# Products of constants on TensorE at the start, between score slots and ahead of the last slots, in an attention and expert kernel; the query operand loaded first

## The chip, the cores and the metric

The kernel runs on one core of a Trainium2 chip. Its time is the device time of one execution in microseconds (us), the median over several runs. The profile is of one execution; its times are counted from that execution's first instruction.

## The reference

One transformer layer on x of 8 batches x 512 tokens x 128 features, float32, with layer norms after both halves.

- Attention: q = x Wq and k = x Wk are turned by rotary tables; 16 head pairs of size 4 (8 key groups), two causal softmaxes per head on the same v, `attn = attn1 - lambda * attn2`, an RMS norm per head, the product with Wo, then `x1 = layernorm(x + attn)`.
- Experts: `route = softmax(x1 @ router_w + router_b)`; each token goes to the expert with the greatest chance (8 experts), `y = (silu(a) * g) @ w2` with `a, g = split(x1 @ w1)`, times that chance, then `layernorm(x1 + y)`.

## The kernel before

**Attention** is cut into 32 "supers" (8 batches x 4, `NS`). A loop over 34 phases (`PHASES = NS + LAG`, `LAG` = 2) overlaps them: in phase g TensorE makes the natural scores of super g (keys along the free dimension, so that VectorE can take row maxima, line 1327), the turned scores of super g - 2 (line 665), whose exponentials ScalarE takes (line 909), and the products with v of super g - 2 (`pv`, line 712, in float32). Phases 0 and 1 have natural scores alone. Phases 32 and 33 (g >= NS) have turned scores and products with v alone. A phase has nine slots t = 0 to 8 (`NC`), each with two score tiles u = 2t and 2t + 1 of 128 x 512. A score tile begins with a mask product (line 628) and is filled by two or four small products with 24 rows (line 646, natural) or 27 rows (line 665, turned). Natural scores go round a ring of three PSUM banks (`nat_b`), turned ones round four (`st_b`), and `pv` adds into one bank (`pv_b`). `nat_wait` makes TensorE wait until VectorE has emptied the bank that comes round again; `rings()` numbers all users of both rings (lines 178 to 206). Other work sits in fixed slots by hand: `uses(g, t)` gives the projections of the next batch's q and k (slots 6 and 8 of a batch's fourth phase before, 2 and 6 of the third), of v, the transposes, Wo, the router and the ranks. `pv` steps 0 to 4 stand in slots 3, 5, 6, 7, 8, and steps 5 to 7 in slots 0 and 1 of the next phase.

**The start** (lines 535 to 555, 790 to 811, 999 to 1020). SyncE loads x (transposed) of batch 0, ScalarE's queue loads the weights and tables; VectorE makes the four rotary products `xr`; TensorE projects q, k (lines 720 and 723, into banks 0 and 1) and v (line 730). ScalarE and VectorE split q and k each into three bfloat16 terms (`part` and `first_rest`). These are written to memory as 12 pieces of 128 KB (six for q from SyncE's queue, line 503; six for k from ScalarE's queue, line 980, which stand among ScalarE's own instructions), and read back by SyncE as operands `kd` and `qd` (line 513), k first. Between the writes and these reads SyncE's queue has the load of batch 1's x (line 552). TensorE's first score waits for both operands of super 0, for the mask table and for v.

**The experts.** Tokens are sorted by expert through memory (POOL's indirect DMA, line 1162; padding by SyncE) and worked on in 23 slots of 256 rows (the last ones partly 128), in three groups that become known one after the other; the last group starts at slot 7 (`FIRST[2]`). TensorE's order is written out by hand: `turn_x(j)` (line 825, transposes of the slot's rows), `hidden(j)` (line 838, eight products 128x128 by 128x256 in float32), `down(j)` (line 851). The attention tail of batch 7 and the router stand between the slots 0 to 6. The rows of slot 7 can be read only when batch 7 is sorted. The last stretch of TensorE's order before the loop over the last group is `hidden(6)`, `down(5)`, `turn_x(7)`.

Of the kernel before, what the change touches and what calls it, by code (L numbers as in the profile page):

```python
# [17 lines left out]
B, T, E = 8, 512, 128  # L18
# [159 lines left out]
def rings():  # L178

    nat, st, nat_out, st_out = {}, {}, 0, 0  # L180
    nat_at, st_at = [], []
    for g in range(PHASES):
        for t in range(NC):
            if g < NS:
                for u in (2 * t, 2 * t + 1):
                    nat["max", g, u] = len(nat_at)
                    nat_out += 1
                    nat_at.append(nat_out)
            if 0 <= g - LAG < NS:
                for u in (2 * t, 2 * t + 1):  # L190
                    st["exp", g - LAG, u] = len(st_at)
                    st_out += 1
                    st_at.append(st_out)
            for name, n in uses(g, t):
                if name in FOR_DVE:
                    nat[name, n] = len(nat_at)
                    nat_out += 1
                    nat_at.append(nat_out)
                else:
                    st[name, n] = len(st_at)  # L200
                    st_out += 4 if name == "v" else 1
                    st_at.append(st_out)
    return nat, st, nat_at, st_at


NAT_NO, ST_NO, NAT_OUT, ST_OUT = rings()
NAT_RING, ST_RING = 3, 4


def build(nc, xT, x, wq, wv, wo, lam, rms, router_w, router_b, w12, c_rope, c_sign, c_ident, c_mask, c_tri, c_iota,  # L210
          c_rows, c_pad, out):
    with ExitStack() as ctx:
# [286 lines left out]
        def write_parts(eng, bn, a):  # L499

            for term, part in TERMS_OF[a]:
                wait(eng, s_split[a], 4 * bn + PART_DONE[part])
                eng.dma_start(qk_parts[bn, a, :, :, term].rearrange("f x d w t -> (f x) (d w) t"),
                              parts[:, a, part, :]).then_inc(s_written[a], 16)
# [17 lines left out]
        @block.sync  # L522
        def _(sp):
            def max_out(s):
                wait(sp, s_sfree, ST_OUT[ST_NO["turn_max", s]])
                for j in range(2):
                    sp.dma_start(max_rows[s, :, :, :, j].rearrange("r k v q l -> (r k v) q l"),
                                 mturn[:, L * j:L * j + L]).then_inc(s_mw, 16)

            def max_in(s):  # L530
                wait(sp, s_mw, 32 * (s + 1))
                for r in range(2):
                    lo = group_of(s, r) + KROWS
                    sp.dma_start(qd[lo:lo + MAXROWS, s % 2].rearrange("p v j t -> p (v j t)"),
                                 max_rows[s, r].rearrange("k v j q l -> k (v j q l)")).then_inc(s_mrow[s % SUPER], 16)

            sp.dma_start(xt_s[:, :], xT[:, 0]).then_inc(s_xt, 16)

            def operands(s):

                b, q = s // SUPER, s % SUPER
                if s >= SUPER:
                    wait(sp, s_st, ST_NO["exp", s - SUPER, NU - 1] + 1)
                for a, dst, done in ((1, kd, s_kd), (0, qd, s_qd)):
                    wait(sp, s_written[a], STORED * (b + 1))
                    load_rows(sp, dst, s, a, done[q])

            sp.wait_ge(s_xr, 4)
            sp.dma_start(bits[:, :, :], c_mask).then_inc(s_bits, 16)
            write_parts(sp, 0, 0)  # L550
            sp.wait_ge(s_first, 3)
            sp.dma_start(xt_s[:, :], xT[:, 1]).then_inc(s_xt, 16)
            sp.wait_ge(s_kminus, 1)
            operands(0)
            for g in range(PHASES):
                if g == 2:

                    sp.dma_start(x_sorted[NX * REGION:SORTED_ROWS, :], c_pad).then_inc(s_spare, 16)
                if g + 1 < NS:
                    operands(g + 1)  # L560
                if 0 <= g - 1 < NS:
                    max_out(g - 1)
                    max_in(g - 1)
                for a in range(2):
                    if batch_of(g, a - 3):
                        write_parts(sp, batch_of(g, a - 3), a)
                b = batch_of(g, -2)
                if b and b + 1 < B:

                    wait(sp, s_sfree, ST_OUT[ST_NO["v", b]])  # L570
                    sp.dma_start(xt_s[:, :], xT[:, b + 1]).then_inc(s_xt, 16)
                for b in range(B - 1):
                    if g == SUPER * b + (CHAIN_SHORT if b == B - 2 else CHAIN)["wo"][0] + 1:

                        emptied(sp, "wo", b)
                        sp.dma_start(xn[:, :, :], x[(b + 1) * T:(b + 2) * T, :].rearrange("(i p) d -> p i d", p=P))\
                            .then_inc(s_xn, 16)

            def weights(j):

                if j in FIRST:
                    sp.wait_ge(s_es, FIRST.index(j) + 1)
                wait(sp, s_y, j - RING + 1)
                c = COLUMN[j]
                row = sp.value_load(es_i[0:1, c:c + 1], min_val=0, max_val=(NX - 1) * P)
                sp.dma_start(wbuf[:, j % RING, :], w12[bass.ds(row, P), :]).then_inc(s_wg[j % RING], 16)

            for j in range(RING):
                weights(j)
            wait(sp, s_st, ST_NO["k2", B - 1] + 1)  # L590
            for j in range(NSLOT):
                if j == RING:
                    sp.wait_ge(s_pad, 1)
                    sp.wait_ge(s_spare, 16)
                    for e in range(NX):
                        row = sp.value_load(pad_i[0:1, e:e + 1], min_val=0, max_val=SORTED_ROWS - PAD)
                        sp.dma_start(x_sorted[bass.ds(row, PAD), :], c_pad).then_inc(s_padded, 16)
                if j >= RING:
                    weights(j)
                if j in FIRST:  # L600
                    i = FIRST.index(j)
                    if i == 2:
                        wait(sp, s_padded, 16 * NX)
                    wait(sp, s_base, i + 1)
                    wait(sp, s_scat[i], 16 * NI * (1 if i else GROUP_BATCH[0] + 1))

                if j >= RING:
                    wait(sp, s_ln, ln_before(j - RING) + 1 + WIDE[j - RING])
                c = COLUMN[j]
                row = sp.value_load(base_i[0:1, c:c + 1], min_val=0, max_val=SORTED_ROWS - SLOT)  # L610
                sp.dma_start(xs[:, j % RING, 0:WIDE[j], :], x_sorted[bass.ds(row, P * WIDE[j]), :]
                             .rearrange("(a p) d -> p a d", p=P)).then_inc(s_xs[j % RING], 16)
            for par in range(2):
                sp.wait_ge(s_outs[par], outs_before(NSLOT, par))
# [3 lines left out]
        def _(pe):  # L618
# [114 lines left out]
            def use(name, n):  # L733
# [53 lines left out]
                    m = project("qk".index(name[0]), bk, HALF[len(name) - 1])  # L787
                m.then_inc(done, 1)

            pe.wait_ge(s_wq, 16)  # L790
            pe.wait_ge(s_sign, 2 + 16)
            pe.wait_ge(s_xr, 4)
# [1 line left out]
                project(a, banks[a], slice(0, T)).then_inc(s_first, 1)  # L794
            pe.wait_ge(s_wv, 16)
            project_v(banks[4]).then_inc(s_first, 1)
            pe.wait_ge(s_bits, 16)
            pe.wait_ge(s_vaug, 4)
            for a in range(2):
# [2 lines left out]
            for g in range(PHASES):  # L802
                for t in range(NC):
                    for u in (2 * t, 2 * t + 1):
                        scores(g, u)
                    for name, n in uses(g, t):
                        use(name, n)
                    if 0 <= g - LAG < NS:
                        for step in PV_AT.get(t, []):
                            pv(g - LAG, step)  # L810
                    if 0 <= g - LAG - 1 < NS:
                        for step in PV_TAIL_AT.get(t, []):
                            pv(g - LAG - 1, step)
# [69 lines left out]
            hidden(6)  # L883
            down(5)
            turn_x(7)
            for j in range(FIRST[2], NSLOT):
                hidden(j)
                if j + 1 < NSLOT:
                    turn_x(j + 1)
                down(j - 1)  # L890
# [4 lines left out]
        def _(act):  # L895
# [77 lines left out]
            part(0, 0)  # L973
            part(0, 1)
            part(1, 0)
            for term, of in TERMS_OF[1]:
                if term == 1:
                    part(1, 1)
                wait(act, s_split[1], PART_DONE[of])
                act.dma_start(qk_parts[0, 1, :, :, term].rearrange("f x d w t -> (f x) (d w) t"), parts[:, 1, of, :])\  # L980
                    .then_inc(s_written[1], 16)
            act.wait_ge(s_first, 3)
            act.wait_ge(s_vzero, 3)
            take_v(banks[4], 0, s_vaug)
# [745 lines left out]
```

## Time and profile before

| | |
|---|---|
| median of 3 runs | 674.54 us |
| lowest and highest | 666.22 and 679.51 us |
| the profiled execution, its own time | 673.9 us |
| its span, first to last instruction | 672.1 us |
| TensorE busy / VectorE / ScalarE / GpSimd | 594.5 / 517.1 / 426.1 / 311.6 us |
| mean granted TensorE clock | 0.921 |

PE is TensorE, DVE is VectorE, ACT is ScalarE, POOL is GpSimd, SP is SyncE; SPq and ACTq are the DMA issues in their queues. The granted clock is a share of full speed: 1.00 is 2.4 GHz, 0.50 is 1.2 GHz. Small products on separate parts of the array run together, so a PE that is busy all the time need not be at its peak.

### The profile page before, as it was taken

Reading aid. Unit: us, or ns where it says so; the run is one execution under the profiler, and the core shown is the slowest. Engines: PE = TensorE matmul, PEld = TensorE weight load, DVE = VectorE, ACT = ScalarE, POOL = GpSimd, SP = SyncE. Lnnn points to the kernel's source line nnn. Section 1 sums busy time; section 2 is a strip of 40 time slices with the busy share of each in tenths; the row PEclk is TensorE's granted clock in tenths of the full one; section 3 lists DMA queues with packets and bytes.
Section 4 is the critical chain, followed back from the end, with each engine's and each line's share of the span. In section 5 each row is a group of like instructions: output and inputs, shape, how many; then the busy total and the mean of one; then the engine's idle time right before and its main releaser. Section 6 shows DMA issues by size and latency. Waiting matters only on the chain.

```text
span 672.1 us, 29739 instructions
## 1 busy us (share of the span) xinstructions
PE 594.5 (88%) x12409; PEld 330.7 (49%) x12409; DVE 517.1 (77%) x1285; ACT 426.1 (63%) x896; POOL 311.6 (46%) x509
## 2 busy tenths in 40 slices
PE   3299999999988999999899899989998798699983
PEld 0144444444443544444344445434444488599982
DVE  2277799998995999798689969988974498656663
ACT  1103688888975887786689768867886535244442
POOL 3222033462855266464528654530635205636674
PEclk9655799999997999997899999998988899899997
DMA  3513313312421241142133113311105543636580
GB/s 123 165 47 101 91 32 88 95 44 70 106 63 44 78 110 32 46 108 76 46 83 102 53 44 79 94 42 33 46 7 202 173 153 125 196 129 194 190 270 20
DMA packets 44486, 63.86 MB, mean 95 GB/s; under 512 B 13440, under 2 KB 35584, under 8 KB 44080
## 3 DMA queue, kind: packets, MB, share of 16 engines
q1 hardware_dynamic: 38816, 54.38, 27.8%
q0 software_dynamic: 2272, 4.69, 2.0%
q10 hardware_dynamic: 3264, 2.89, 1.4%
q8 instruction: 98, 1.61, 1.0%
q14 instruction: 36, 0.29, 0.1%
HBM read 43.88 MB, written 21.65 MB: 98 GB/s over the span
## 4 chain that ended last, share of the span: by engine, by line
PE 60%; DVE 24%; issue 7%; POOL 3%; DMA 2%; ACT 2%; ACTq 0%; SPq 0%; POOLq 0%; DVEq 0%
PE bank L712 16%; DVE mr L1327 14%; PE bank L646 9%; PE bank L628 9%; PE bank L838 7%; PE bank L720 3%; PE bank L851 3%; PE bank L749 2%; PE bank L665 2%; PE bank L723 2%; PE bank L759 1%; POOL out_dram L1204 1%; DVE rl L1313 1%; PE bank L730 1%; DMA rope<-in_c_rope 1%
## 5 line engine op out<-in xcount | busy, mean ns | idle before, releaser
L1327 DVE TENSOR_REDUCE mr<-bank 128x8 f32<-128x512 f32 x576 | 369.3, 681 | 70.9 <-PE bank L646 55.7
L909 ACT ACTIVATE work<-bank 128x512 f32<-128x512 f32 x576 | 314.7, 601 | 90.0 <-PE bank L665 74.0
L646 PE MATMUL bank<-kd,qd 24*64 24x192 bf16 (+7 forms) x2048 | 180.0, 304 | 2.9 <-issue 2.8
L712 PE MATMUL bank<-work,v_aug 128*32 128x512 f32 (+7 forms) x2048 | 181.6, 433 | 0.7 <-issue 0.7
L628 PEld LDWEIGHTS bank<-bits 32*64 32x64 bf16 x4608 | 80.6, 106 | 189.3 <-DVE mr L1327 130.5
L665 PE MATMUL bank<-qd,kd 27*64 27x128 bf16 (+7 forms) x2048 | 169.7, 295 | 3.2 <-issue 3.2
L628 PE MATMUL bank<-bits 32*64 32x64 bf16 (+2 forms) x4608 | 136.6, 215 | 29.9 <-DVE mr L1327 13.7
L838 PE MATMUL bank<-xr,wbuf 128*128 128x256 f32 (+1 forms) x368 | 76.6, 364 | 8.7 <-DVE xr L1582 4.3
L1086 POOL CAST msplit<-mt 128x32 bf16<-128x32 f32 x32 | 6.7, 210 | 162.5 <-DVE mt L1337 162.4
L646 PEld LDWEIGHTS bank<-kd,qd 24*64 24x64 bf16 x2048 | 70.8, 114 | 5.0 <-issue 5.0
L712 PEld LDWEIGHTS bank<-work,v_aug 128*32 128x32 f32 x2048 | 46.7, 110 | 53.1 <-issue 23.7
L838 PEld LDWEIGHTS bank<-xr,wbuf 128*128 128x128 f32 x368 | 63.5, 199 | 16.9 <-DVE xr L1582 5.4
L665 PEld LDWEIGHTS bank<-qd,kd 27*64 27x64 bf16 x2048 | 67.5, 111 | 4.5 <-issue 4.5
L1020 ACT ACTIVATE sa<-bank 128x256 f32<-128x256 f32 (+1 forms) x92 | 30.7, 350 | 52.6 <-PE bank L838 42.0
L1162 POOL DMA_INDIRECT x_sorted<-x_all,pos_u x32 | 31.8, 992 | 38.3 <-DVE pos_u L1417 30.8
L1619 DVE TENSOR_TENSOR u_s<-sa,bank 128x256 f32<-128x256 f32 (+1 forms) x92 | 32.7, 376 | 19.0 <-ACT sa L1020 18.5
L1204 POOL DMA_INDIRECT out_dram<-ynorm,row_u x39 | 39.6, 1015 | 9.0 <-issue 8.7
L1058 POOL TENSOR_TENSOR xr<-xt_s,rope 128x512 f32<-128x512 f32 x28 | 34.7, 1271 | 16.3 <-DMA xt_s<-in_xT 16.3
L851 PE MATMUL bank<-wbuf,u_s 128*128 128x128 f32 x312 | 38.6, 276 | 0.0
L1214 POOL TENSOR_TENSOR rstd<-var,half 128x2 f32<-128x2 f32 (+1 forms) x23 | 15.5, 673 | 48.9 <-DVE var L1608 48.7
L851 PEld LDWEIGHTS bank<-wbuf,u_s 128*128 128x128 f32 x312 | 36.7, 192 | 0.1
L720 PE MATMUL bank<-xr,wq_s 128*32 128x256 f32 (+1 forms) x240 | 24.0, 476 | 10.5 <-DVE xr L1262 10.5
(182 smaller groups left out, 618.6 us busy)
## 6 DMA issues: line engine op xcount, KB each, us to landing
wbuf<-in_w SPq DMA_DIRECT2D x23, 768.0 KB
qk_parts<-parts SPq DMA_DIRECT2D x90, 128.0 KB
kd<-qk_parts SPq DMA_DIRECT2D x64, 96.0 KB
qd<-qk_parts SPq DMA_DIRECT2D x64, 96.0 KB
x_sorted<-in_c_pad SPq DMA_DIRECT2D x9, 390.0 KB, 4.2
xr<-x_sorted SPq DMA_DIRECT2D x16, 130.0 KB
xt_s<-in_xT SPq DMA_DIRECT2D x8, 256.0 KB, 4.2
xn<-in_x SPq DMA_DIRECT2D x7, 256.0 KB, 3.9
```

The source lines that it names most:

```text
L628: pe.matmul(bk[L * c:L * c + L, :].rearrange("p (n t) -> p n t", t=L)[:, first:first + step * (wide - 1) + 1:step, cols], unit_h[lo:lo + L ...
L646: m = pe.matmul(bk[L * c:L * c + L, cols], qd[lo:lo + KROWS, s % 2, second, c, L * n:L * n + L], kd[lo:lo + KROWS, s % 2, second, c, 0:key ...
L665: m = pe.matmul(bk[L * c:L * c + L, cols], kd[lo:lo + KROWS + MAXROWS, s % 2, second, c, L * n:L * n + L], qd[lo:lo + KROWS + MAXROWS, s % ...
L712: m = pe.matmul(pv_b[32 * t:32 * t + 32, L * kb:T], v_aug[:, vb, kv + v, kb, :], cols, start=kb == 0, stop=True, skip_group_check=True)
L720: pe.matmul(bk[lo:lo + 32, cols], wq_s[:, 2 * a, lo:lo + 32], xr[:, 2 * f, cols], start=True, stop=False)
L838: m = pe.matmul(banks[f][:, h * SLOT:h * SLOT + P * WIDE[j]], wbuf[:, n, h * FFN + f * P:h * FFN + (f + 1) * P], xst[:, n % 2, 0:P * WIDE[j]],
L851: m = pe.matmul(banks[5 + n % 2][:, a * P:(a + 1) * P], u_s[:, n % 2, f, a * P:(a + 1) * P], wbuf[:, n, 2 * FFN + f * P:2 * FFN + (f + 1) ...
L909: nc.scalar.activation(prob[:, pos, r, :], st_b[no % ST_RING][:, :], ACT.Exp, scale=HD ** -0.5).then_inc(s_sfree, 1)
L1058: nc.gpsimd.tensor_tensor(xr[:, i, :], xt_s[:, :], rope[:, i, :], ALU.mult).then_inc(s_xr, 1)
L1204: nc.gpsimd.indirect_dma_start(out=out, out_offset=bass.IndirectOffsetOnAxis(row_u[:, j, a:a + 1], 0), in_=ynorm[:, j % 2, a, :], in_offse ...
L1327: V.tensor_reduce(mr[:, s % 2, u % 2, i, i:i + NB], nat_b[no % NAT_RING][:, :].rearrange("p (n t) -> p n t", t=L), AX.X, ALU.max)\
L1619: V.tensor_tensor(u_s[:, j % 2, f, 0:cols], sa[:, f, 0:cols], banks[f][:, SLOT:SLOT + cols], ALU.mult)\
```

## The change

- Ahead of everything on TensorE, once GpSimd has filled `kd` with a constant, 20 products 128x128 by 128x512 in bfloat16 of that constant into `pv_b` (`busy_early`).
- After the first projections, 20 products 128x128 by 128x256 in float32 of the projection's weights with themselves into `pv_b` (`busy`), ahead of the waits for the first scores.
- In phases 0 and 1, two such products behind the scores of every slot, and in phase 2 one in slots 0 to 2. In phases 32 and 33, two behind the scores of every slot, into the `nat_b` bank that comes next, behind a `nat_wait` on it.
- Behind `turn_x(7)`, a wait until the ranks of batch 7 are read from `pv_b`, and 20 such products.
- At the start, SyncE issues three of the six writes of k (the terms of the second and third part) behind the six of q; ScalarE makes both of its parts of k and only then issues the other three. SyncE then loads the operands of super 0, q ahead of k, and only after them x of batch 1.

No result of the added products is read.

```diff
@@ rings @@
+                    nat_place.append((g, t))
@@ sync @@
-                for a, dst, done in ((1, kd, s_kd), (0, qd, s_qd)):
+                for a, dst, done in ((0, qd, s_qd), (1, kd, s_kd))[::-1 if s else 1]:
...
             write_parts(sp, 0, 0)
+            for term, of in TERMS_OF[1]:
+                if of:
+                    wait(sp, s_split[1], PART_DONE[of])
+                    sp.dma_start(qk_parts[0, 1, :, :, term].rearrange("f x d w t -> (f x) (d w) t"), parts[:, 1, of, :])\
+                        .then_inc(s_written[1], 16)
+            sp.wait_ge(s_kminus, 1)
+            operands(0)
             sp.wait_ge(s_first, 3)
             sp.dma_start(xt_s[:, :], xT[:, 1]).then_inc(s_xt, 16)
-            sp.wait_ge(s_kminus, 1)
-            operands(0)
@@ tensor @@
+            def busy_early(n):
+                for _ in range(n):
+                    pe.matmul(pv_b[:, :], kd[:, 0, 0, 0, 0:P], kd[:, 1, 0, 0, :], start=True, stop=True)
+            def busy(n, bk=pv_b):
+                for _ in range(n):
+                    pe.matmul(bk[:, 0:SLOT], wq_s[:, 0, :], wq_s[:, 0:2, :].rearrange("p c m -> p (c m)"),
+                              start=True, stop=True)
+            pe.wait_ge(s_kminus, 1)
+            busy_early(20)
             pe.wait_ge(s_wq, 16)
...
             project_v(banks[4]).then_inc(s_first, 1)
+            busy(20)
             pe.wait_ge(s_bits, 16)
...
                     for u in (2 * t, 2 * t + 1):
                         scores(g, u)
+                    if g < LAG:
+                        busy(2)
+                    elif g == LAG and t < min(PV_AT):
+                        busy(1)
+                    elif g >= NS:
+                        no = sum(1 for at in NAT_PLACE if at < (g, t))
+                        nat_wait(pe, no)
+                        busy(2, nat_b[no % NAT_RING])
...
             turn_x(7)
+            emptied(pe, "rank", B - 1)
+            busy(20)
             for j in range(FIRST[2], NSLOT):
@@ scalar @@
             part(1, 0)
+            part(1, 1)
             for term, of in TERMS_OF[1]:
-                if term == 1:
-                    part(1, 1)
-                wait(act, s_split[1], PART_DONE[of])
-                act.dma_start(...).then_inc(s_written[1], 16)
+                if not of:
+                    act.dma_start(...).then_inc(s_written[1], 16)
```

## Rows read from the trace of the kernel before

**Rows 1.** The page, part 2: granted clock in 40 slices, in tenths
```profile
PEclk9655799999997999997899999998988899899997
```

**Rows 2.** Stretches: length, busy PE, PEld, DVE, ACT, POOL (instructions), clock, DMA, GB/s
```profile
29.70:44.03 14.33, 13.81 (x169) 6.53 (x170) 11.66 (x22) 0.04 (x1) 0.21 (x1) 0.50 0.36 95
44.03:58.51 14.48, 13.75 (x174) 6.39 (x171) 10.60 (x21) 1.87 (x6) 4.26 (x7) 0.50 0.31 87
58.51:76.39 17.88, 17.33 (x324) 7.88 (x323) 11.91 (x21) 11.08 (x23) 4.39 (x8) 0.50 0.32 86
76.39:88.50 12.11, 11.97 (x357) 5.45 (x353) 11.61 (x21) 10.39 (x23) 0.91 (x4) 0.97 0.14 41
498.12:509.75 11.63, 11.44 (x229) 5.85 (x225) 6.08 (x29) 10.44 (x23) 3.12 (x8) 1.00 0.11 30
509.75:526.90 17.15, 15.29 (x251) 7.06 (x247) 7.16 (x40) 11.90 (x24) 8.35 (x10) 0.90 0.62 219
516.60:520.60 4.00, 4.00 (x28) 1.31 (x29) 1.54 (x8) 2.15 (x5) 0.95 (x1) 0.61 0.99 374
```

**Rows 3.** Timeline at the start: start us, us, engine, line, what, count
```profile
0.76 1.80 POOL L1045 MEMSET kd<- 128x2048 f32 x1
10.54 1.93 PE L720 MATMUL bank<-xr,wq_s 128*32 128x512 f32 x8 [10.54 <-DVE xr L1262]
13.93 1.94 PE L720 MATMUL bank<-xr,wq_s 128*32 128x512 f32 x8
15.64 1.09 PE L723 MATMUL bank<-xr,wq_s 128*32 128x512 f32 x8
16.66 1.10 PE L730 MATMUL bank<-wv_s,xt_s 128*128 128x64 f32 x8
```

**Rows 4.** Timeline of ScalarE and the two queues, 10 to 30 us
```profile
14.24 0.60 ACT L970 ACTIVATE parts<-bank 128x512 bf16<-128x512 f32 x1 [10.32 <-PE bank L723]
16.79 0.60 ACT L970 ACTIVATE parts<-bank 128x512 bf16<-128x512 f32 x1 [0.57 <-PE bank L723]
17.42 1.92 ACTq L980 DMA_DIRECT2D qk_parts<-parts  x3
...
14.86 4.08 SPq L503 DMA_DIRECT2D qk_parts<-parts  x6
24.12 1.79 SPq L513 DMA_DIRECT2D kd<-qk_parts  x2
```

**Rows 5.** Chain that ended last: start us, us, what
```profile
21.28 2.76 DMA qk_parts<-parts
26.74 2.82 DMA qd<-qk_parts
38.06 1.01 PE bank L720 x8
39.07 0.85 PE bank L723 x8
...
527.33 4.29 issue
```

**Rows 6.** Timeline of VectorE in phase 0
```profile
30.55 8.46 DVE L1327 TENSOR_REDUCE mr<-bank 128x8 f32<-128x512 f32 x14 [9.81 <-PE bank L646]
```

**Rows 7.** Timeline of TensorE in phases 32 and 33
```profile
507.71 0.29 PE L628 MATMUL bank<-bits 32*64 32x128 bf16 x7
508.16 0.85 PE L712 MATMUL bank<-work,v_aug 128*32 128x384 f32 x8
512.73 0.41 PE L764 MATMUL bank<-ident,x_all 128*128 128x128 f32 x2 [1.41 <-POOL x_all L1150]
```

**Rows 8.** Timeline of TensorE ahead of the last slots
```profile
580.31 0.44 PE L825 MATMUL bank<-ident,xr 128*128 128x128 f32 x2 [3.19 <-DMA xr<-x_sorted]
583.31 6.59 PE L838 MATMUL bank<-xr,wbuf 128*128 128x256 f32 x16 [2.57 <-DVE xr L1582]
591.75 3.62 PE L838 MATMUL bank<-xr,wbuf 128*128 128x256 f32 x16
```

More of the change, by code:

```diff
@@ L180, in rings @@
     nat, st, nat_out, st_out = {}, {}, 0, 0
-    nat_at, st_at = [], []
+    nat_at, st_at, nat_place = [], [], []
     for g in range(PHASES):
@@ L198, in rings @@
                     nat_at.append(nat_out)
+                    nat_place.append((g, t))
                 else:
@@ L202, in rings @@
                     st_at.append(st_out)
-    return nat, st, nat_at, st_at
-NAT_NO, ST_NO, NAT_OUT, ST_OUT = rings()
+    return nat, st, nat_at, st_at, nat_place
+NAT_NO, ST_NO, NAT_OUT, ST_OUT, NAT_PLACE = rings()
 NAT_RING, ST_RING = 3, 4
@@ L975, in _ @@
             part(1, 0)
+            part(1, 1)
             for term, of in TERMS_OF[1]:
-                if term == 1:
-                    part(1, 1)
-                wait(act, s_split[1], PART_DONE[of])
-                act.dma_start(qk_parts[0, 1, :, :, term].rearrange("f x d w t -> (f x) (d w) t"), parts[:, 1, of, :])\
-                    .then_inc(s_written[1], 16)
+                if not of:
+                    act.dma_start(qk_parts[0, 1, :, :, term].rearrange("f x d w t -> (f x) (d w) t"), parts[:, 1, of, :])\
+                        .then_inc(s_written[1], 16)
             act.wait_ge(s_first, 3)
```

## The prediction

> **What bounds the kernel now.** I read the page's slices of the granted clock first. A reader sees a long stretch at half speed near the start, from about slice 3 to slice 5, then full speed with short dips [rows 1]. Next, busy time by stretch, cut at the phases: phases 0, 1 and 2 take 14.33, 14.48 and 17.88 us, all at 0.50, while phase 3, which does more, takes 12.11 us at 0.97 [rows 2]. Then the timeline and the chain at both ends. At the start the chain is: rotary products, projections, splitting, the last write of a part (21.28 to 24.04 us), then the last read of an operand (ends at 29.56 us), and phase 0 starts at 29.7 us [rows 3 to 5]. In phases 0 and 1 VectorE takes a row maximum every 8.46 / 14 = 0.60 us, so 1.21 us a slot [rows 6]; TensorE at half speed just follows it, and each projection between slots costs it 1.01 + 0.85 = 1.86 us, which VectorE then waits for [rows 5]. In phases 32 and 33 there are no row maxima. TensorE is busy 11.44 of 11.63 us and 15.29 of 17.15 us [rows 2]: it is the bound there itself. Ahead of the last slots it waits for the rows of slot 7 and for VectorE's copy, and then begins at half speed [rows 8].
>
> The sum is made against the profiled execution's own 673.9 us, 0.6 under the median of the runs shown.
>
> **The start.** GpSimd's fill of kd ends at 2.56 us [rows 3]. The clock column shows 1.00 ahead of the first change it records, but the durations say otherwise: four groups of four projection products side by side take 1.7 us each until 15.64 us and 0.86 us behind it, so the array ran at 1.2 GHz for the first 5.1 us of its work and then at 2.4 [rows 3]. If the 20 early products bring the same rise, they run at 0.43 us each (an estimate: 512 columns at 1.2 GHz) for some 5 to 7 us and at 0.21 after it: they end between 8.6 and 10.2 us, before the projection's inputs are ready at 10.5. Cost nothing; q is then ready at 12.35 instead of 14.24 us (first ScalarE part) and k at 14.1 instead of 16.79 [rows 4].
>
> Splitting takes turns of 0.60 us on ScalarE and 0.69 on VectorE: parts of q at 13.0, 14.3, 15.1, of k at 15.0, 16.4, 17.1. SyncE issues its six writes of q from 13.0 at 4.08 / 6 = 0.68 us each and its three of k to 19.1; ScalarE issues its three (1.92 us) from 16.4 to 18.4 [rows 4]. Before, the last was issued at 21.28. With the same 2.76 us to landing [rows 5], k stands in memory at 21.3 instead of 24.04. The reads of q (1.5 us of issue) now lie in the wait for k; the two reads of k then take 0.94 us to the second's issue and 2.82 to its landing [rows 4, 5]: phase 0 can start at 25.3, **4.4 us earlier**. The other end: if the twelve writes are bound by the memory and take the 9.2 us from first issue to landing that they take now, 3.0 us; the early clock alone, with nothing from the order, 1.9; all reads landing a little faster, 5. The load of x for batch 1 moves behind the reads, and its four rotary products end near 32 us; the first user is the projection in slot 6, at about 34: covered, with 2 us to spare. The 20 products behind the projection of v (which now ends near 15.1) take 20 x 0.43 = 8.6 us, until 23.7, inside the wait for the operands. They cost nothing, and leave 1.6 us idle instead of 11.9, so that phase 0 should start at full speed.
>
> **Phases 0 to 3.** A product 128x128 by 128x256 in float32 costs 3.45 / 8 = 0.43 us at 2.4 GHz (eight from 591.75 us; the next work follows at 595.2) and 6.59 / 8 = 0.8 at mostly 1.2 [rows 8]. The two score tiles of a slot with one kind of score take 508.16 - 507.71 = 0.45 us at full speed [rows 7]. A slot of phases 0 and 1 becomes 0.45 + 2 x 0.43 = 1.31 us on TensorE, a little over VectorE's 1.21, so TensorE is the bound: 9 x 1.31 + 2 x 0.93 (projections at half of 1.86) = 13.6 us and 13.75 with the transpose of maxima, against 14.33 and 14.48: **-1.5 us** for both. The other ends: -2.6 each, if only VectorE's pace counts (10.9 us and 0.8 of other work), and about +12 each if the clock stays low (9 x (0.9 + 1.6) + 3.7 = 26.2). Phase 2 resembles phase 3, without its three late pv steps (1.6 us) and its transpose of ot (0.6), with the projection of v (0.9) and three products (1.3): 12.1 to 12.3 us against 17.88, **-5.6**; phase 3 loses its low first 0.7 us, -0.35. Bounds: -5.8, and +2.4 at low clock.
>
> **Phases 32 and 33.** 18 slots x 2 x 0.43 = 15.5 us of products on the engine that sets the pace. What covers them: the wait of 1.41 us for x_all [rows 7]; the stretch of 4.0 us at 0.61 (516.6 to 520.6), which at full speed is worth 1.9 [rows 2] if the products keep the clock; and the pause of 4.29 us behind the last pv (527.33) [rows 5], during which TensorE issues nothing and which I take as tied to POOL's indirect writes behind the ranks, not to TensorE's own amount of work: it covers the last two slots, 1.7 us. 15.5 - 5.0 = **+10.5**. Bounds: +15.5 with no cover; +5.6 if every idle microsecond of both phases, the whole pause and the low clock behind it give way. The ring wait added there costs nothing: three entries back in the ring is always an old one.
>
> **Ahead of the last slots.** The products start behind the transposes, at 580.75 us, last 8.6 and end at 589.35. The eight products of slot 7 began at 583.31 and ended at 589.9, mostly at low clock [rows 8]; now they run from 589.35 at full speed, to 592.8. **+3.0**: warming costs more than it warms. A gain is excluded while the copy that they wait for ends only near 583.3 (TensorE is busy with products until long after), the other end is +10 (all at low clock). The following slots are bound by TensorE, so it stays.
>
> Sum: 673.9 - 4.4 - 1.5 - 5.6 - 0.35 + 10.5 + 3.0 = 675.6, said as **676 us**: no change. What is won at the start is spent at the end.
>
> **The rivals.** *The products don't hold the clock in phases 0 to 2.* For it: small gaps remain in every slot, and a stretch with PE busy most of the time stayed at 0.50 for 54 us. Against it: that stretch had products of 24 of 128 rows; here two thirds of each slot are products over the whole array, and such work raised the clock at 15.64 and within 6.59 us at 583.31 [rows 3, 8]. Price at low clock throughout: 2 x (12 + 0.75) + 8 = 33 us over the forecast; for half of the slots 16.5, 692 us. It decides from about 12 us over, a third of the slots. Slower. The Trainium skill (TensorE: Matmul & The Clock Gate, section "A second HAM failure mode: psum-queue depth-cycling") says that gaps between groups of products in a ring of banks can make the clock swing between its levels. By that rule this rival would be the case; phases 3 on, with the same ring, stand at 0.97 and 1.00 here, which speaks against it.
>
> *The added products are really in idle time* (lower ends): the tail costs 5.6, and phases 0 and 1 go at VectorE's pace (-5.2 in place of -1.5). 676 - 4.9 - 3.7 = 667 us. For it: busy time of small products is modelled, ScalarE is busy 10.44 and 11.90 us in the two phases and so nearly as loaded [rows 2]. Against it: the score tiles and pv steps follow each other without a gap at full-speed durations [rows 7].
>
> *The tail pays in full*: the pauses come with POOL's writes wherever TensorE stands and nothing is covered, +15.5: 681 us. For it: the pause has no waiting partner in the trace. Against: the wait for x_all must shrink.
>
> *The new order of loads brings nothing*, as the writes of k end last anyway and only the early clock counts: 676 + 2.5 = 678.5 us, inside the forecast's range.
>
> **How the numbers follow.** Forecast with the fourth rival's case 0.58, low clock 0.08, idle time 0.19, full tail 0.15. The likeliest gives 676. The range holds the second and third rival and stops short of the first: 664 to 688. A measurement tells about 2% here, 13.5 us. Faster by more needs the lower ends and a better start together: 0.12. Slower by more needs the low clock, or the full tail with a low clock ahead of the last slots: 0.10. Same: 0.78.
>
> **What would show it.** Right: projections of q at 0.86 us per group from 10.5 us; phase 0 starting at 25 to 26 us; clock at 1.00 from there to past 77 us; slots of 1.3 us in phases 0 and 1, with VectorE waiting for TensorE; phase 2 near 12.3 us; phases 32 and 33 together near 39 us in place of 28.8; the products of slot 7 starting some 6 us later, counted from its transposes, and taking 3.5. Wrong: a clock of 0.50 within phases 0 to 2; phases 32 and 33 below 35 us; a phase 0 that waits for `xr` in slot 6.

## The result and the profile after

The changed kernel takes 689.15 us (median of 10 runs, 687.46 to 695.44) against 674.95 for the one before: a ratio of 1.027, 95% interval 1.022 to 1.032. It is slower by 2.7%, and outside the range that was forecast. Its profiled execution has a span of 687.8 us against 672.1. Medians are of all executions of a kernel, while the ratios leave out the slow ones (over 1.5% above the fastest of the same kernel), so that a ratio can differ from the quotient of two medians.

The page's clock slices show that the change does what it says to the clock. The low stretch of slices 3 to 5 is gone [rows 1], and yet the kernel is slower.

```profile
PEclk9899999999998999999997999989999999999997
```

Busy time by stretch, with the columns of [rows 2]: phases 0, 1 and 2, then phases 32 and 33 with the pause behind them, then from the transposes of slot 7 to those of slot 8.

```profile
28.10:46.80 18.70, 18.66 (x204) 10.71 (x204) 12.21 (x22) 0.00 (x0) 5.03 (x5) 0.82 0.30 69
46.80:62.70 15.90, 15.90 (x219) 9.38 (x219) 11.96 (x23) 1.90 (x6) 4.37 (x8) 1.00 0.30 82
62.70:75.00 12.30, 12.13 (x338) 6.18 (x339) 10.99 (x20) 10.44 (x22) 4.38 (x8) 1.00 0.30 79
500.40:543.50 43.10, 41.60 (x528) 24.00 (x520) 14.23 (x76) 22.14 (x43) 13.20 (x18) 1.00 0.35 114
591.60:605.60 14.00, 14.00 (x58) 12.06 (x59) 3.90 (x16) 1.83 (x5) 5.19 (x7) 0.88 0.43 148
```

Phases 0 and 1 take 18.7 and 15.9 us at 0.82 and 1.00, where they took 14.33 and 14.48 at 0.50 [rows 2]: double the clock for part of them, and longer. Phase 2 took 17.88 and takes 12.3.

Timeline of TensorE at the start. L800 are the early products, L805 all other added ones.

```profile
2.62 7.21 PE L800 MATMUL bank<-kd 128*128 128x512 bf16 x20 [2.62 <-POOL kd L1076]
11.47 1.06 PE L727 MATMUL bank<-xr,wq_s 128*32 128x512 f32 x8 [1.64 <-DVE xr L1293]
15.98 8.85 PE L805 MATMUL bank<-wq_s 128*128 128x256 f32 x40
28.14 0.23 PE L635 MATMUL bank<-bits 32*64 32x64 bf16 x6 [3.31 <-DMA kd<-qk_parts]
```

The projections run at full speed from their first (1.06 us a group, 1.93 before [rows 3]). The products behind them end at 24.8 us, and then TensorE waits 3.31 us for k; the clock is low for part of phase 0 again. Timeline of SyncE's queue and of ScalarE's, the same stretch:

```profile
14.07 3.86 SPq L505 DMA_DIRECT2D qk_parts<-parts  x6
17.97 2.00 SPq L556 DMA_DIRECT2D qk_parts<-parts  x3
20.14 1.77 SPq L515 DMA_DIRECT2D qd<-qk_parts  x2
23.52 1.54 SPq L515 DMA_DIRECT2D kd<-qk_parts  x2
...
16.80 2.08 ACTq L1011 DMA_DIRECT2D qk_parts<-parts  x3
```

Chain that ended last, the same stretch: the last write of k that it names, and the last read.

```profile
19.26 4.24 DMA qk_parts<-parts
24.32 3.58 DMA kd<-qk_parts
```

q's reads go out at 20.14, k's at 23.52, when k's last part has landed. The issue of the last write ends near 19.9 us, 2 us earlier than before, but the reads of k come only 0.6 us earlier (24.12 in [rows 4]): the write on the chain takes 4.24 us to land, where it took 2.76 [rows 5].

Two slots of phase 0 at full clock, TensorE and then VectorE:

```profile
37.25 0.30 PE L635 MATMUL bank<-bits 32*64 32x128 bf16 x7
...
37.70 1.13 PE L805 MATMUL bank<-wq_s 128*128 128x256 f32 x4
38.76 0.29 PE L635 MATMUL bank<-bits 32*64 32x128 bf16 x7
...
37.79 1.29 DVE L1358 TENSOR_REDUCE mr<-bank 128x8 f32<-128x512 f32 x2 [0.22 <-PE bank L653]
39.30 1.29 DVE L1358 TENSOR_REDUCE mr<-bank 128x8 f32<-128x512 f32 x2 [0.22 <-PE bank L653]
```

Read the distances between the starts: 0.45 us of scores, then 38.76 - 37.70 = 1.06 us until the next scores, for two products that cost 0.43 each in a row (8.85 us for 20 above). A slot is 1.51 us, and VectorE waits 0.22 in each.

Ahead of the last slots, TensorE:

```profile
591.59 0.50 PE L855 MATMUL bank<-ident,xr 128*128 128x128 f32 x2 [3.87 <-DMA xr<-x_sorted]
591.88 10.47 PE L805 MATMUL bank<-wq_s 128*128 128x256 f32 x40
602.18 3.62 PE L868 MATMUL bank<-xr,wbuf 128*128 128x256 f32 x16
605.63 0.38 PE L855 MATMUL bank<-ident,xr 128*128 128x128 f32 x2
```

The ledger of the two profiled executions, each mark read from the timelines, in us from the first instruction; the last column is what the stretch up to the mark adds to the difference:

| mark | before | after | difference | of this stretch |
|---|---|---|---|---|
| first score of phase 0 | 29.70 | 28.14 | -1.6 | -1.6 |
| phase 2 begins | 58.5 | 62.7 | +4.2 | +5.8 |
| phase 3 begins | 76.4 | 75.0 | -1.4 | -5.6 |
| last maxima (phase 31) | 499.4 | 500.4 | +1.0 | +2.4 |
| first hidden product | 531.6 | 543.5 | +11.9 | +10.9 |
| transposes of slot 7 | 580.3 | 591.6 | +11.3 | -0.6 |
| transposes of slot 8 | 589.7 | 605.6 | +15.9 | +4.6 |
| end | 672.1 | 687.8 | +15.7 | -0.2 |

### The profile page after: what moved, and what is told of

It is laid out like the page before. It is cut to its first block, busy times and chain, and to the rows that moved or that the text cites. A ratio compares the mean times of both kernels' runs of the same rounds, so it can differ in the third digit from the quotient of the medians.

```text
span 687.8 us, 30239 instructions
## 1 busy us (share of the span) xinstructions
PE 633.5 (92%) x12659; PEld 363.5 (53%) x12659; DVE 517.8 (75%) x1285; ACT 426.3 (62%) x896; POOL 311.3 (45%) x509
## 4 chain that ended last, share of the span: by engine, by line
PE 63%; DVE 22%; issue 6%; DMA 3%; ACT 2%; POOL 2%; SPq 0%; POOLq 0%; ACTq 0%; DVEq 0%
PE bank L719 16%; DVE mr L1358 14%; PE bank L635 8%; PE bank L653 8%; PE bank L805 8%; PE bank L868 7%; PE bank L881 3%; PE bank L727 3%; PE bank L672 2%; PE bank L756 2%; PE bank L730 2%; PE bank L766 1%; POOL out_dram L1235 1%; ACT v_aug L948 1%; DVE rl L1344 1%
## 5 line engine op out<-in xcount | busy, mean ns | idle before, releaser
L719 PE MATMUL bank<-work,v_aug 128*32 128x512 f32 (+7 forms) x2048 | 179.6, 428 | 0.5 <-issue 0.3
L653 PE MATMUL bank<-kd,qd 24*64 24x128 bf16 (+7 forms) x2048 | 166.0, 291 | 3.6 <-issue 3.5
L672 PE MATMUL bank<-qd,kd 27*64 27x512 bf16 (+7 forms) x2048 | 166.1, 290 | 3.3 <-issue 3.3
L635 PEld LDWEIGHTS bank<-bits 32*64 32x64 bf16 x4608 | 75.8, 104 | 172.0 <-DVE mr L1358 122.5
L635 PE MATMUL bank<-bits 32*64 32x64 bf16 (+2 forms) x4608 | 129.5, 212 | 19.3 <-DVE mr L1358 11.4
L719 PEld LDWEIGHTS bank<-work,v_aug 128*32 128x32 f32 x2048 | 46.7, 110 | 54.2 <-issue 23.9
L868 PE MATMUL bank<-xr,wbuf 128*128 128x256 f32 (+1 forms) x368 | 72.3, 350 | 2.5 <-DVE xr L1613 1.8
L653 PEld LDWEIGHTS bank<-kd,qd 24*64 24x64 bf16 x2048 | 65.9, 109 | 6.9 <-issue 6.9
L868 PEld LDWEIGHTS bank<-xr,wbuf 128*128 128x128 f32 x368 | 60.6, 191 | 9.4 <-DVE xr L1613 2.7
L805 PE MATMUL bank<-wq_s 128*128 128x256 f32 x230 | 64.7, 418 | 0.0
L1051 ACT ACTIVATE sa<-bank 128x256 f32<-128x256 f32 (+1 forms) x92 | 30.5, 349 | 54.1 <-PE bank L868 43.1
L805 PEld LDWEIGHTS bank<-wq_s 128*128 128x128 f32 x230 | 43.0, 202 | 13.1 <-issue 8.2
L1245 POOL TENSOR_TENSOR rstd<-var,half 128x2 f32<-128x2 f32 (+1 forms) x23 | 15.5, 673 | 51.8 <-DVE var L1639 51.7
```

What stands on the lines that cost most here:

```text
L635: pe.matmul(bk[L * c:L * c + L, :].rearrange("p (n t) -> p n t", t=L)[:, first:first + step * (wide - 1) + 1:step, cols], unit_h[lo:lo + L ...
L653: m = pe.matmul(bk[L * c:L * c + L, cols], qd[lo:lo + KROWS, s % 2, second, c, L * n:L * n + L], kd[lo:lo + KROWS, s % 2, second, c, 0:key ...
L672: m = pe.matmul(bk[L * c:L * c + L, cols], kd[lo:lo + KROWS + MAXROWS, s % 2, second, c, L * n:L * n + L], qd[lo:lo + KROWS + MAXROWS, s % ...
L719: m = pe.matmul(pv_b[32 * t:32 * t + 32, L * kb:T], v_aug[:, vb, kv + v, kb, :], cols, start=kb == 0, stop=True, skip_group_check=True)
L805: pe.matmul(bk[:, 0:SLOT], wq_s[:, 0, :], wq_s[:, 0:2, :].rearrange("p c m -> p (c m)"), start=True, stop=True)
L868: m = pe.matmul(banks[f][:, h * SLOT:h * SLOT + P * WIDE[j]], wbuf[:, n, h * FFN + f * P:h * FFN + (f + 1) * P], xst[:, n % 2, 0:P * WIDE[j]],
```

## The experiments

**First: which edit costs what.** Three kernels undo parts of the change, one adds the products of phases 32 and 33 (the tail) alone to the kernel before.

```diff
@@ no_tail @@
-                    elif g >= NS:
-                        no = sum(1 for at in NAT_PLACE if at < (g, t))
-                        nat_wait(pe, no)
-                        busy(2, nat_b[no % NAT_RING])
@@ no_last @@
-            emptied(pe, "rank", B - 1)
-            busy(20)
@@ start_only: both of these, and @@
                     if g < LAG:
-                        busy(2)
+                        busy(0)
                     elif g == LAG and t < min(PV_AT):
-                        busy(1)
+                        busy(0)
```

`tail_only` is the kernel before with only the `elif g >= NS` part.

> The changed kernel without its products in phases 32 and 33. Theory A (these products cost 1.06 us per slot on an engine that sets the pace; hidden(0) then began 10.9 us later than the end of phase 31 explains, and 1.4 us came back as the slots 0 to 2 ran at full speed): 689.2 - 9.5 = 680 us (678 to 682), with the first hidden product some 32 us behind the last maxima. Theory B (the idle time hides them and something else is slow): 687 us or more.

> The changed kernel without the 20 products ahead of slot 7. Theory A (10.5 us of products push slot 7 back by more than the full clock gives): 689.2 - 4.6 = 684.6 us (683 to 687), with the eight products of slot 7 taking about 6 us at low clock. Theory B (the full clock is worth its price): 689 us or more.

> Of the change only the start: early products, q loaded first, 20 products behind the projections; none in phases 0 to 2, none later. Theory A (the start is worth the 1.6 us by which phase 0 began earlier, and the clock is low from then to phase 2 as before): 673.4 us (671 to 675), phases 0 to 2 of 14.3, 14.5 and 17.9 us. Theory B (the 4.4 us of the prediction, missed once by chance): 670.5 us or less.

> The kernel before with the products of phases 32 and 33 alone. Theory A: 675.0 + 9.5 = 684.5 us (682.5 to 686.5). Theory B (the loss comes from how the edits meet, or from where the clock happens to fall): 677 us or less.

Measured, as medians, with the ratio to the kernel before, which was run again beside them (674.56 us; the ratio of `after` is the one of the result). The three stretches are of one profiled execution each:

| | median, us | ratio and interval | first maximum to the last of phase 2 | last maxima to first hidden product | slot 7 to slot 8 (transposes) |
|---|---|---|---|---|---|
| before | 674.56 | | 46.6 | 32.2 | 9.4 |
| after | 689.15 | 1.027 (1.022 to 1.032) | 47.2 | 43.1 | 14.0 |
| no_tail | 677.43 | 1.004 (1.000 to 1.008) | 45.7 | 31.2 | 13.8 |
| no_last | 687.92 | 1.018 (1.010 to 1.025) | 45.6 | 45.7 | 9.7 |
| start_only | 672.39 | 0.989 (0.981 to 0.998) | 46.6 | 31.2 | 8.2 |
| tail_only | 685.57 | 1.011 (1.006 to 1.017) | 43.9 | 43.6 | 9.1 |

Theory A holds for the tail from both sides: 31.2 us without its products and 43.6 with them alone. The whole time of `no_tail` is 2.6 us better than expected, that of `tail_only` 1.1 us worse. `no_last` saves the 4.3 us of its stretch, as expected, but its median only fell by 1.2: in its profiled execution phases 3 to 31 took 430.7 us instead of 424.5, and the stretch from the last maxima to the first hidden product 45.7 instead of 43.1, and the edit touches neither (below). `start_only` came within 1 us. With low clock in the first three phases it is as fast there as the changed kernel at (mostly) full clock. In `tail_only` and in `early_only` below, which add nothing to these phases, the clock rose near 68 us by itself, within phase 2, and they took 43.9 and 44.0 us. So what the products give in phase 2 varies with the execution that they are compared with.

**Where the first hidden product comes from.** The pause behind the last pv [rows 5] was taken as tied to POOL's indirect writes. Timelines of the kernel before, of the changed kernel, of `tail_only` and of `no_tail`: the last products of the ranks on TensorE (shown for the changed kernel), POOL's last of four writes, VectorE's copy of the turned rows of slot 0, and the first hidden product. ("remote" stands where the wait ended by an event that no instruction in the profile accounts for.)

```profile
528.88 0.96 POOL L1162 DMA_INDIRECT x_sorted<-x_all,pos_u  x1 [0.30 <-issue]
531.09 0.42 DVE L1582 COPY xr<-bank 128x256 f32<-128x256 f32 x1 [2.00 <-remote]
531.61 1.62 PE L838 MATMUL bank<-xr,wbuf 128*128 128x256 f32 x3 [4.29 <-issue]
```

```profile
534.91 0.17 PE L789 MATMUL bank<-cnt,tri 128*128 128x8 bf16 x1
540.72 0.96 POOL L1193 DMA_INDIRECT x_sorted<-x_all,pos_u  x1 [0.30 <-issue]
542.96 0.42 DVE L1613 COPY xr<-bank 128x256 f32<-128x256 f32 x1 [2.04 <-PE bank L855]
543.49 1.75 PE L868 MATMUL bank<-xr,wbuf 128*128 128x256 f32 x7 [0.59 <-issue]
```

```profile
537.86 0.95 POOL L1184 DMA_INDIRECT x_sorted<-x_all,pos_u  x1 [0.30 <-issue]
540.09 0.42 DVE L1604 COPY xr<-bank 128x256 f32<-128x256 f32 x1 [2.03 <-PE bank L847]
540.62 3.69 PE L860 MATMUL bank<-xr,wbuf 128*128 128x256 f32 x16 [1.40 <-issue]
```

```profile
523.44 0.96 POOL L1189 DMA_INDIRECT x_sorted<-x_all,pos_u  x1 [0.30 <-issue]
525.67 0.42 DVE L1609 COPY xr<-bank 128x256 f32<-128x256 f32 x1 [2.03 <-remote]
526.19 5.96 PE L864 MATMUL bank<-xr,wbuf 128*128 128x256 f32 x16 [3.42 <-issue]
```

The product begins 0.1 us behind the end of VectorE's copy in all four, and `hidden(0)` waits for that copy in the program (`s_xst`), although TensorE's own pause is between 0.6 and 4.3 us. The copy begins 2.2 us behind the start of POOL's last write. That doesn't show that it waits for the write: POOL's writes start from `pos_u`, and VectorE's last steps ahead of the copy follow `pos_u` too, the last of them ending 2.00 to 2.04 us ahead of the copy, so that either would keep this distance. What holds the copy wasn't tried. What is fixed is the whole path from the ranks: 8.4 us from the end of their products on TensorE, in slot 6 of phase 33, to the first hidden product, in all four. The added products up to that slot therefore stand on the path, sixteen groups of the eighteen, and the two groups behind it are covered.

**Second: is the idea sound in another place or size?**

```diff
@@ bridge_30: no_tail and no_last, and @@
-            busy(20)
+            busy(30)
             pe.wait_ge(s_bits, 16)
@@ one_each: bridge_30, and @@
                     if g < LAG:
-                        busy(2)
+                        busy(1)
@@ last_ahead: the kernel before, and @@
+            emptied(pe, "rank", B - 1)
+            busy(9)
             turn_x(7)
```

`order_only` is the kernel before with the edits of the sync and scalar blocks alone.

> The changed kernel with 30 products in place of 20 behind the first projections, and without those of phases 32 and 33 and ahead of slot 7. Theory A (the idle 3.3 us ahead of phase 0 is what lowered the clock in it; the slots alone keep it high): no low clock from 16 us on, phase 0 14.3 us from the first to past the last maximum instead of 15.9 to 17.4, and about 671.5 us. Theory B (gaps between groups of products lower the clock anyway): low clock within phase 0 or 1 again, 674 us or more.

> As bridge_30, with one product per slot in phases 0 and 1 in place of two. Theory A (a slot with one costs 0.45 + 0.70 = 1.15 us, under VectorE's 1.21, and still keeps the clock): phase 0 near 12 us, phase 1 near 15.3, phase 2 near 13: 666 to 669 us. Theory B (one product is too little work for the full clock): the clock falls in phase 0 and stays low to phase 2, 674 us or more.

> The kernel before with nine products ahead of the transposes of slot 7, in the idle time, instead of twenty behind them. Theory A (the idea is sound and only the place was wrong): full clock in slot 7's products, 6.4 us from the transposes of slot 7 to those of slot 8 in place of 9.4: 674.6 - 3.0 = 671.6 us. Theory B (the wait for VectorE's copy behind the transposes lowers the clock anyway): 674.6 us.

> The kernel before with the new order of writes and loads alone, no added product. Theory A (the order is worth what the early clock is not: k's last write 1 us earlier and q's reads hidden): phase 0 begins 1.5 to 2 us earlier, 673 us. Theory B (the writes are bound by memory and k lands last anyway): phase 0 begins as before, within 0.4 us, 674.6 us.

Busy time by stretch of `bridge_30`, phases 0 to 2:

```profile
28.20:43.70 15.50, 15.50 (x205) 9.05 (x204) 12.20 (x22) 0.00 (x0) 4.81 (x5) 1.00 0.33 71
43.70:59.50 15.80, 15.80 (x209) 9.33 (x205) 11.86 (x23) 1.90 (x6) 4.39 (x8) 1.00 0.29 81
59.50:71.90 12.40, 12.23 (x336) 6.21 (x339) 11.09 (x20) 10.41 (x22) 4.38 (x8) 1.00 0.30 79
```

Theory A: with no gap ahead of phase 0 the clock stays at 1.00 throughout. Phase 0 then takes 15.5 us instead of 18.7, so the low clock at its beginning cost 3.2. (`combined` below, with 1.34 us of idle time ahead of phase 0, stayed at 1.00 too.) The 30 products are more than the wait: TensorE starts phase 0 at 28.20 us without having waited, while `no_last`, where the reads of k went out at the same time (22.51 against 22.56), starts it at 26.28. So part of what the clock gave was paid at the start. And 15.5 and 15.8 us at full clock with two products a slot are still more than 14.33 and 14.48 at half clock with none. The time is 671.0 us, ratio 0.992 (0.988 to 0.997), as theory A had it.

`one_each` had a median of 671.85 us over 4 runs (664.07 to 680.85), too few for an interval, and above the 666 to 669 expected. In its profiled execution phases 0, 1 and 2 ended 40.8 us behind the first maximum, against 46.6 before and 47.2 with two products; the full clock was there but for one spell of 3.4 us in phase 1. Its first score came only at 30.15 us, when its 30 products ended. The reads of k went out at 23.93; with the 4.62 us that the changed kernel has from there to its first score this is an estimated 1.6 us lost.

`last_ahead`, the timeline of TensorE:

```profile
580.43 4.05 PE L800 MATMUL bank<-wq_s 128*128 128x256 f32 x18
584.32 0.38 PE L843 MATMUL bank<-ident,xr 128*128 128x128 f32 x2
586.80 3.72 PE L856 MATMUL bank<-xr,wbuf 128*128 128x256 f32 x16 [2.10 <-DVE xr L1602]
590.35 0.38 PE L843 MATMUL bank<-ident,xr 128*128 128x128 f32 x2
```

The nine products fill the wait for the rows, the eight of slot 7 run at full clock in 3.7 us instead of 6.6 [rows 8], and from transposes to transposes it takes 6.0 us in place of 9.4. The 9.4 is one execution, though: in the nine kernels that add nothing at this place the stretch took 7.7 to 9.7 us, so the gain is between 1.7 and 3.7. Theory A, and the time agrees: 671.9 us, ratio 0.995 (0.990 to 1.000), an interval that ends at no change.

`order_only`, the timeline of SyncE's queue and TensorE's first score:

```profile
15.36 3.87 SPq L505 DMA_DIRECT2D qk_parts<-parts  x6
19.60 1.82 SPq L556 DMA_DIRECT2D qk_parts<-parts  x3
21.53 1.78 SPq L515 DMA_DIRECT2D qd<-qk_parts  x2
23.57 1.54 SPq L515 DMA_DIRECT2D kd<-qk_parts  x2
```

```profile
27.49 0.31 PE L635 MATMUL bank<-bits 32*64 32x64 bf16 x7 [8.92 <-DMA kd<-qk_parts]
```

The first score is at 27.5 us, 2.2 earlier than before, with no early clock at all. Counted from the first projection, which moves by up to 1.3 us between executions, it is 16.45 us in place of 19.16, so 2.7 earlier. The reads of k go out at 23.57, as in the changed kernel (23.52), whose first write was issued 1.3 us earlier. So the order gives what the start gives, and the early clock nothing on top, though by few executions: the six kernels with both and no more than 25 products behind the projections, the changed kernel among them, took 15.5 to 16.9 us from the first projection to the first score, in one profiled execution each. The trace follows theory A; the time, 675.93 us against 676.09 for the kernel before beside it, ratio 0.994 (0.989 to 1.000), doesn't decide, and 673 was expected.

**Third.**

```diff
@@ early_only: the kernel before, and @@
+            pe.wait_ge(s_kminus, 1)
+            busy_early(20)
@@ tail_one: tail_only, with @@
-                        busy(2, nat_b[no % NAT_RING])
+                        busy(1, nat_b[no % NAT_RING])
@@ combined: no_tail, with @@
-                        busy(2)
+                        busy(1)
-            busy(20)
+            busy(25)
             pe.wait_ge(s_bits, 16)
+            emptied(pe, "rank", B - 1)
+            busy(9)
             turn_x(7)
-            emptied(pe, "rank", B - 1)
-            busy(20)
```

The names `early_only` and `tail_one` say their edits; `combined` puts together what had gained.

> The kernel before with the 20 early products alone. In the new order they brought nothing: k's loads were issued at 23.5 us with them and at 23.6 without. Theory A (the writes are bound by memory, in the old order too): the first score 0 to 1 us earlier than before, counted from the first projection, 674 us. Theory B (the clock gain of 1.9 to 2.7 us passes through in the old order): 2 us or more earlier, 672.5 us.

> The kernel before with one product per slot in phases 32 and 33 in place of two (tail_only had two). Theory A (a group costs some 0.2 us to begin, and 0.43 per product): from the last maxima to hidden(0) about 32.2 + 18 x 0.64 - 2 = 41 to 42 us less what the wait for x_all covers, so 38 to 41. Theory B (a product costs 0.53 whatever their number): 32.2 + 11.4 / 2 = 38 us or less. Time 681 us by A.

> The start of the changed kernel with 25 products behind the projections, one per slot in phases 0 to 2, none in phases 32 and 33, nine ahead of the transposes of slot 7. The sum of what the parts showed (start -2.5, phases 0 to 2 -5.8, last slots -3.4) gives 674.6 - 11.7 = 663 us. If the parts don't add, since later low spells fall elsewhere, 668 us.

`early_only`: first score at 28.59 us with the first projection at 11.47, so 17.1 us from one to the other against 19.2 before: in the old order the early clock does pass through (theory B for the start), and with the new order it doesn't. The time is 676.71 us (672.5 was expected), ratio 0.995 (0.990 to 1.000). Counted in this way the early clock alone is worth 2.0 us, the order alone 2.7 and both together 2.5 in the changed kernel, so they don't add.

`tail_one`: 688.69 us where 681 was expected, ratio 1.017 (1.009 to 1.024), so no better than `tail_only` (1.006 to 1.017). Timeline of TensorE, a slot in phase 32:

```profile
511.20 0.41 PE L667 MATMUL bank<-qd,kd 27*64 27x192 bf16 x7
511.54 0.70 PE L800 MATMUL bank<-wq_s 128*128 128x256 f32 x2
512.17 0.32 PE L714 MATMUL bank<-work,v_aug 128*32 128x64 f32 x8
```

One product takes 512.17 - 511.54 = 0.63 us of the order, two take 1.06: 0.43 each and 0.20 for the group. From the last maxima to hidden(0) it was 42.0 us, just over theory A's 38 to 41 and near the 43.6 with two products. With one, a pause at 521 to 522 us was followed by low clock from 524.0 to 534.3, and a product cost 1.0 to 1.2 us there; with two the clock was full from 491 us to the first hidden product. Fewer products are 18 x 0.43 = 7.7 us less, and 1.6 came of it; 10.3 us at half speed can have cost 5.2 of the rest. One execution each, so this isn't shown to be the rule.

`combined`: 674.48 us over 6 runs (663.84 to 689.34), no interval; neither expected value. Because it spread so widely it was run again with slightly fewer products, 24 behind the projections and eight ahead of the transposes.

> As combined, with 24 products behind the projections and eight ahead of the transposes of slot 7. The last maxima of phase 2 near 67 us (77.2 before) and 6 us from the transposes of slot 7 to those of slot 8 again. Theory A (what these parts save is kept, and the spread of the runs comes from low spells of the clock in phases 3 to 33, which none of the parts touches): a median near 674.6 - 10 = 665 us, with single runs 10 us about it. Theory B (the spells come back more often and take it back): 672 us or more.

`combined_b`: 672.27 us over 6 runs (662.49 to 681.15), against 676.29 for the kernel before beside it: 0.6% less by the medians, and theory B. The ratio, 0.986 (0.979 to 0.993), rests on three of the six executions, so that the kernel is faster is not shown. Busy time by stretch of phases 0 to 2, first in `combined`, then in `combined_b`:

```profile
27.10:39.80 12.70, 12.70 (x192) 6.59 (x195) 11.28 (x20) 0.00 (x0) 4.94 (x4) 1.00 0.45 104
39.80:53.20 13.40, 12.78 (x189) 6.58 (x187) 11.30 (x24) 1.90 (x6) 4.49 (x8) 1.00 0.25 65
53.20:66.00 12.80, 12.44 (x340) 6.37 (x339) 11.49 (x21) 10.59 (x22) 4.40 (x8) 1.00 0.34 90
```

```profile
28.00:40.60 12.60, 12.60 (x197) 6.50 (x186) 11.34 (x21) 0.00 (x0) 4.93 (x4) 1.00 0.48 101
40.60:60.90 20.30, 19.68 (x212) 8.55 (x210) 12.81 (x27) 1.90 (x6) 4.47 (x8) 0.60 0.29 82
60.90:80.00 19.10, 18.91 (x329) 8.83 (x327) 11.29 (x18) 11.62 (x23) 4.38 (x8) 0.50 0.22 60
```

With one product a slot the clock can be held, and then the three phases take 38.9 us in place of 46.7; or it falls, and then they take 52.0. The profiled execution of `combined_b` was one of its longer ones (677.7 us), so this shows what can happen and not how often. Two products a slot held it in each of the four profiled executions that had them, from phase 1 on.

## Why the prediction was wrong, step by step

The forecast was 676 us, no change; the result is 13 us more.

*Phases 0 and 1, the step that failed most.* The step was "A slot of phases 0 and 1 becomes 0.45 + 2 x 0.43 = 1.31 us", for -1.5 us in all; the slot took 1.51 us, and the two phases +5.8. The mechanism was named (TensorE takes over from VectorE as the bound), its size was not. The 0.43 was read from eight products in a row; a group among score tiles costs 0.20 more, which `tail_one` and `tail_only` show by 0.63 and 1.06. That is 18 x 0.20 = 3.6 us. Another 3.2 is the low clock at the beginning of phase 0, shown by `bridge_30`, where the forecast said "so that phase 0 should start at full speed": it had 1.6 us idle ahead of phase 0, and it was 3.3. The two are 6.8 of the 7.3 us by which the term missed.

*The start.* The term was -4.4, measured -1.6 (the first projection came 0.9 us later in that execution, so -2.5 counted from it). The step "With the same 2.76 us to landing" failed: the write on the chain took 4.24 us to land, 1.5 more, and the read of k 3.58 instead of 2.82. With the new order alone the landing was short (2.74 us on the chain of `order_only`); with the early clock as well the first write is issued 1.3 us earlier, and k has landed at the same time (23.5 us in both). The bound named beside it, that the twelve writes take their 9.2 us whatever is issued when, came nearer: 9.4 us from the first issue to landing here, though 8.2 in `order_only`, so it is no constant. That it gives 3.0 was a slip; with the prediction's own times it is 3.5.

*Phase 2* was forecast at 12.1 to 12.3 us and took 12.3.

*Phases 32 and 33* were forecast at +10.5 and gave +10.9, by luck: two terms missed in opposite ways. The products cost 18 x 1.06 = 19.1 us, not 15.5; so 8.2 us were covered, not 5.0. Of these the two slots behind the ranks are 2.1, as the prediction argued with 1.7. `tail_only` gives +11.4 with these products alone, and without them `no_tail` is 1 us below the kernel before.

*Slips without effect.* The early products were to end "between 8.6 and 10.2 us"; the rates given there make it 9.3 to 10.3, and it was 9.8. The 4.0 us at 0.61 are worth 1.6 us at full speed, not 1.9.

*Ahead of the last slots* the term was +3.0 and measured +4.6: the direction and the mechanism held, the products took 10.3 us until slot 7's began instead of 8.6, since part of them ran at low clock. `last_ahead` shows that the same idea gains in that place, 1.7 to 3.7 us, if the products stand ahead of the transposes.

*The rivals.* Products that don't hold the clock: for two products a slot this didn't happen once phase 0 was running; the rule of the Trainium skill on gaps between groups in a ring of banks (TensorE: Matmul & The Clock Gate, "A second HAM failure mode: psum-queue depth-cycling") did not decide these phases, which stood at 1.00 in `bridge_30`. With one product a slot the clock did fall, in `one_each` and `combined_b`. Products that lie in idle time: no, from both sides. The tail in full (+15.5): no. The rival that the order brings nothing had the wrong half: the order alone brings 2.7 us, and the early clock adds nothing to it. Whether memory or the DMA engines limit the writes wasn't separated.

*The sum.* Forecast errors of 7.3 (phases 0 and 1), 2.8 (start), 1.6 (last slots) and 0.4 (tail) and 2.7 in phases 3 to 31 (+2.4 where -0.35 was forecast, within what executions differ by), less 0.6 and 0.2 behind the first hidden product, are the 14 us between forecast and this execution.

## What to carry to other kernels

Work that is added only to keep TensorE's clock up must stand where TensorE truly waits, and its price is read from where it will stand: between other small products, not from a run of its own kind. Compare the stage at full clock with the added work against the stage at half clock without it. Here half clock cost little in phases 0 and 1, since VectorE set the pace of their slots: with one product a slot and full clock (`combined`) a slot still took 1.2 us, and the phases 12.7 and 13.4 us in place of 14.3 and 14.5. The larger part, 5.1 us, lay in phase 2. Put such products ahead of the wait that they are to bridge, in the number that fills it, and not behind it.

## What was unexpected of the hardware

- **The clock stayed low while TensorE was busy.** It stayed at 0.50 through phases 0 to 2 with TensorE busy 13.81 of 14.33, 13.75 of 14.48 and 17.33 of 17.88 us, mostly on products of 24 to 32 rows [rows 2], and at 1.00 with two full-array products in every 1.5 us. With one in every 1.2 us it was held in `combined`, fell for 3.4 us in `one_each` and from 44.8 to 92.6 us in `combined_b`.
- **Low spells in the steady phases go with the spread.** From the last maxima of phase 2 to those of phase 31, which no edit touches, executions took 420.1 us with 20 us of low clock (`one_each`), 422.2 with 31 (before), 424.5 with 34 (after) and 430.7 with 51 (`no_last`); the other ten profiled executions lie between 420.8 and 429.2 us, with 24 to 55 us of low clock. That is about 10 us of the 10 to 20 by which executions of one kernel differ here. What brings the spells wasn't tried.
- **Engines stand still together ahead of the first hidden product.** VectorE's copy and ScalarE's first instruction of that stretch begin within 0.05 us of each other, 2.2 us behind the start of the last of POOL's four indirect writes, in four kernels, although ScalarE's input was ready between 1.2 and 4.1 us earlier. The cause wasn't tried.
- **The clock column shows 1.00 ahead of the first change recorded**, while the durations were those of 1.2 GHz [rows 3].
